# Batch 1's work in another order on four queues, and no filler products on TensorE at the start

**Profiler page.** One profiled execution on the slowest core, in us unless ns is written; L12 is line 12 of the kernel. 1 busy time (PEld: TensorE's weight loads), 2 busy tenths in 40 slices (PEclk: granted clock), 3 DMA queues, 4 the chain that ended last, 5 costly groups with the idle time before them and its releaser, 6 DMA issues.

```text
span 944.8 us, 13584 instructions
## 1 busy us (share of the span) xinstructions
PE 932.2 (99%) x4205; PEld 747.2 (79%) x4205; DVE 805.3 (85%) x1184; ACT 274.4 (29%) x343; POOL 440.5 (47%) x613
## 2 busy tenths in 40 slices
PE   8999999999999999999999999999999999999997
PEld 7577887878888787887878888787888878788785
DVE  7899979898888888887988888888888988888655
ACT  5534133132322413222241422313232231323211
POOL 3354444644445463454555346355444536446022
PEclk9999999999999999999999999999999999999999
DMA  9974567658565674856758475764847566475331
GB/s 324 338 284 156 187 171 227 189 136 241 155 219 138 204 207 117 237 140 217 178 161 233 118 236 139 236 168 137 242 144 224 138 217 190 121 233 146 94 85 64
DMA packets 98994, 174.56 MB, mean 185 GB/s; under 512 B 11552, under 2 KB 50464, under 8 KB 95008
## 3 DMA queue, kind: packets, MB, share of 16 engines
q0 software_dynamic: 22976, 66.07, 29.1%
q1 hardware_dynamic: 44032, 91.87, 28.0%
q10 hardware_dynamic: 31968, 16.39, 5.9%
HBM read 141.54 MB, written 32.75 MB: 184 GB/s over the span
## 4 chain that ended last, share of the span: by engine, by line
PE 86%; DVE 7%; DMA 3%; issue 1%; ACT 1%; SPq 1%; ACTq 0%; DVEq 0%; POOL 0%; POOLq 0%
PE hid_ps L1502 22%; PE hid_ps L1503 21%; PE hid_ps L1504 21%; PE o_ps L1603 3%; PE o_ps L1601 3%; PE made_ps L1603 3%; PE made_ps L1601 3%; PE made_ps L1602 3%; PE o_ps L1602 3%; PE made_ps L1454 1%; DMA h_turned<-y_sb 1%; DMA keep<-int_W 1%; DVE v_ring L984 1%; DVE yst L1014 1%; DVE y_sb L1011 1%
## 5 line engine op out<-in xcount | busy, mean ns | idle before, releaser
L1502 PE MATMUL hid_ps<-cat_hi,w_hi 128*128 128x512 f32 x1008 | 396.6, 393 | 1.1 <-DVE cat_lo L989 1.1
L1503 PE MATMUL hid_ps<-cat_lo,w_hi 128*128 128x512 f32 x1008 | 392.7, 390 | 0.0
L1504 PE MATMUL hid_ps<-cat_hi,w_lo 128*128 128x512 f32 x1008 | 392.3, 389 | 0.0
L1502 PEld LDWEIGHTS hid_ps<-cat_hi,w_hi 128*128 128x128 f32 x1008 | 189.1, 188 | 50.9 <-issue 11.1
L1504 PEld LDWEIGHTS hid_ps<-cat_hi,w_lo 128*128 128x128 f32 x1008 | 189.2, 188 | 40.1
L1503 PEld LDWEIGHTS hid_ps<-cat_lo,w_hi 128*128 128x128 f32 x1008 | 189.2, 188 | 38.2
L553 POOL DMA_INDIRECT pw_rows<-pw,path_now x64 | 89.3, 1396 | 114.2 <-DVE y_sb L1030 98.4
L560 POOL DMA_INDIRECT pw_rows<-cp,class_now x64 | 87.7, 1371 | 41.8 <-DVE y_sb L1005 24.8
L740 ACT ACTIVATE cat_hi<-v_ring 128x1024 fp32r<-128x1024 f32 x64 | 66.7, 1060 | 134.2 <-issue 83.2
L574 POOL DMA_DIRECT2D r_sb<-x x60 | 56.9, 949 | 98.8 <-DVE r_sb L1093 92.7
L766 ACT ACTIVATE z_sb<-hid_ps,batch_bias 128x512 f32<-128x512 f32 x64 | 43.9, 689 | 169.8 <-PE hid_ps L1504 168.2
(11 more groups left out here) (179 smaller groups left out, 1366.8 us busy)
## 6 DMA issues: line engine op xcount, KB each, us to landing
x_sb<-xp SPq DMA_DIRECT2D x16, 1024.0 KB, 5.1
out<-r_sb SPq DMA_DIRECT2D x63, 256.0 KB, 2.0
xc<-xT SPq DMA_DIRECT2D x15, 1024.0 KB, 8.6
h_turned<-y_sb ACTq DMA_DIRECT2D x60, 256.0 KB
r_sb<-x POOLq DMA_DIRECT2D x60, 256.0 KB, 4.3
v_ring<-h_turned SPq DMA_DIRECT2D x60, 256.0 KB, 2.8
stats_bc<-token_stats SPq DMA_DIRECT2D x120, 64.0 KB
ids_sb<-ids SPq DMA_DIRECT2D x16, 256.0 KB, 5.2
```

Source lines behind the costliest of these rows:

```text
L1502: pe.matmul(acc, w1_hi[:, k, cols], hi, start=start, stop=False)
L1503: pe.matmul(acc, w1_hi[:, k, cols], lo, start=False, stop=False)
L1504: return pe.matmul(acc, w1_lo[:, k, cols], hi, start=False, stop=stop)
```

**Timings so far.**

| what | value |
|---|---|
| median of 3 runs | 945.82 us (945.7 to 946.86) |
| the profiled execution's own time | 946.53 us |
| its span | 944.8 us |
| TensorE busy | 932.2 us (99%) |
| VectorE busy | 805.3 us (85%) |
| GpSimd busy | 440.5 us (47%) |
| ScalarE busy | 274.4 us (29%) |
| mean granted TensorE clock | 0.997 |

**Task.**

```python
def _ln(x, g, b):
    m = jnp.mean(x, axis=-1, keepdims=True)
    v = jnp.mean((x - m) ** 2, axis=-1, keepdims=True)
    return (x - m) * jax.lax.rsqrt(v + EPS) * g + b

def _mlp_ln(s, W1, b1, W2, b2, g, b):
    return _ln(jax.nn.silu(s @ W1 + b1) @ W2 + b2, g, b)

h = _ln(_ln(x, pw_g[pathway_ids], pw_b[pathway_ids]), cp_g[compartment_ids], cp_b[compartment_ids])
t = _ln(x, tm_g[time_steps], tm_b[time_steps])
m, n, r = (x + _mlp_ln(state, ...)[:, None, :] for state in (memory, noise, resource))
s = _ln(x, ms_g[scale_type], ms_b[scale_type])
w = jax.nn.softmax(aw)
cat = jnp.concatenate([w[0] * h, w[1] * t, w[2] * m, w[3] * n, w[4] * r, w[5] * s], axis=-1)
out = x + _mlp_ln(cat, int_W1, int_b1, int_W2, int_b2, int_g, int_be)
```

**Patch.** It drops both groups of filler products from TensorE's first chunk. In the chunk of batch 1 it moves batch 2's work: on ScalarE and VectorE the first pair of x's blocks of batch 2 goes ahead of batch 1's h blocks, and on VectorE the third tile's output statistics go there too, while `scaled_next` comes after the fourth tile's statistics. On SyncE's queue the store of the statistics is split from the broadcast; for batches 0 and 1 it is issued ahead of the reads of h. The loop's order is kept as it was.

```diff
-WARM = (18, 8)
@@ SyncE
-            def spread_stats(b):
+            def stats_write(b):
                 sp.wait_ge(pack_turned, b)
                 sp.dma_start(stats_dram, pack_rows[:, :]).then_inc(stats_out, 16)
+
+            def spread_stats(b):
                 sp.wait_ge(stats_out, 16 * b)
@@ SyncE, chunk
+                if isinstance(b, int) and b < 2:
+                    stats_write(b + 1)
                 if not first:
                     h_read(b, 0)
                     h_read(b, 1)
+                if not (isinstance(b, int) and b < 2 or last):
+                    stats_write(b + 1)
                 if not last:
                     spread_stats(b + 1)
@@ ScalarE, chunk
+                if first:
+                    x_high(b + 1, 0)
                 h_high(b, 0)
                 h_high(b, 1)
                 if not last:
-                    x_high(b + 1, 0)
+                    if not first:
+                        x_high(b + 1, 0)
                     x_high(b + 1, 1)
@@ VectorE, chunk
+                if first:
+                    x_low(b + 1, 0)
+                    out_stats(b - 1, 2)
                 h_low(b, 0)
                 h_low(b, 1)
+                if not (first or last):
+                    x_low(b + 1, 0)
+                if not first:
+                    out_stats(b - 1, 2)
                 if not last:
-                    x_low(b + 1, 0)
-                out_stats(b - 1, 2)
-                if not last:
-                    onehots(b + 1)
+                    onehot_next(b + 1)
+                if not (first or last):
+                    scaled_next(b + 1)
                 out_sum(b - 1, 2)
                 if not last:
                     y_add(b + 1, 0)
                     x_low(b + 1, 1)
                 out_stats(b - 1, 3)
+                if first:
+                    scaled_next(b + 1)
                 if not last:
                     centre(b + 1)
@@ TensorE
-            def warm(n):
-                for i in range(n):
-                    pe.matmul(mean_ps[:, 0:P], sel_all, sel_all, start=True, stop=True)
             def first_chunk():
                 pe.wait_ge(sel_ready, 1)
-                warm(WARM[0])
                 x_high_part(0)
                 x_low_part(0)
-                warm(WARM[1])
                 x_high_part(1)
                 x_low_part(1)
                 mean_first()
```

More of the change, by code:

```diff
@@ L941, in scaled_first @@
                                          ALU.is_equal, ALU.mult).then_inc(scaled_ready, 1)
-            def onehots(b):
-                onehot_next(b)
-                scaled_next(b)
             def onehot_next(b):
```

**Estimate beforehand.** TensorE was taken to bound the kernel, busy 932.2 of 944.8 us. With 0 for the start and 1.1 us of waiting removed, 945.82 - 1.1 = 944.7 us; predicted 944.8 us, range 943.4 to 947.2 us.

**Effect.** The edit hardly moved the run time (-0.13%).

The changed kernel takes 945.26 us (median of 22 runs, 945.06 to 945.79), against 946.62 us (median of 22 runs, 945.7 to 948.61) of the kernel before, timed beside it: a ratio of 0.9987, 95% interval 0.9982 to 0.9993, so 0.13% faster. The profiled execution took 945.68 us, its span is 943.9 us, 0.9 us shorter than before. The runs also lie closer together: 0.7 us from the fastest to the slowest, against 2.9 us.

A forecast was written before the change was run, and what follows sets the result against it.

The forecast's parts named there:

- The sum: Whole kernel: TensorE's wait at batch 2's first t and s pair goes, no later wait returns it; 945.82 - 1.1 = 944.7 us.
- Why VectorE was late: Batch 1, 120 to 130 us: VectorE, busy only 6.24 of 10 us, stands at the statistics' broadcast and enters batch 2 late.
- How much VectorE regains: Batch 1 into batch 2: the new order regains 3.8 us on VectorE, more than TensorE's 1.09 us wait.
- The start: Blocks 0 and 1: fillers buy nothing, 3.4 us at half speed stays, block 1 starts 0.84 us earlier but loses it again.
- Sum for the start: 0.: Start of the kernel: dropping the fillers neither gains nor costs time, 0 us in sum.
- The feared slow case: Blocks 1 and 2 at half speed after new gaps: 944.7 + 4.1 = 948.8 us; chance of slower 0.18.

**Why the prediction was right, and where it was not.**

The cause of the gain is that VectorE no longer stands in batch 1's chunk for data that come back from DRAM. In the kernel before it stood there 4.6 us in all, entered batch 2 late, and TensorE, which is busy for 99% of the span, stood 1.09 us for it. With the new orders of ScalarE and VectorE alone the kernel took 945.30 us, a ratio of 0.9982 (interval 0.9973 to 0.9991), as much as the whole change; with the early store of the statistics alone it took 945.67 us, a ratio of 0.9987 (0.9978 to 0.9996). With its fillers alone dropped it took 947.5 us, a ratio of 1.0005 (0.9994 to 1.0016): no gain.

- **The sum.** Forecast were 1.1 us less than 945.82 us, 0.12%; measured were 0.13% less (0.07 to 0.18%), 945.26 us. The 1.09 us wait is gone from the trace, and no later wait took it back. This step held. The time itself owes something to luck: the base of the sum was the median of 3 runs, 0.8 us under that of the 22 runs, 946.62 us, and the difference of the medians came out 0.26 us larger than forecast, so the two errors partly cancel.
- **Why VectorE was late.** The prediction put its whole gap of 3.8 us between 120 and 130 us down to the broadcast of the statistics, as its own reading. That step failed for more than half of the gap. The waits of the kernel before are 2.0 us for the statistics, of which 1.2 us lie ahead of 130 us, and ahead of them 2.3 + 0.3 us for h's blocks, which come back from DRAM and are rounded by ScalarE. The change treats both: x's low half and output statistics move ahead of h, `scaled_next` moves behind the fourth tile. Either part alone took TensorE's wait away: with the early store alone VectorE was 0.14 us ahead of TensorE in the trace, with the engines' orders alone 1.54 us.
- **How much VectorE regains.** 3.8 us were claimed, the pair came 152.74 - 150.33 = 2.4 us earlier. More than 1.09 us was needed, so the size did not matter.
- **The start.** It was forecast that block 0 waits for ScalarE's weights, that its first products run at the lower rate, that block 1 begins 0.84 us earlier (0.9 us measured), and that the mean's product takes this back; all held in the trace of the changed kernel. The 3.4 us at half speed stayed too, by the starts of the products: block 0's first eight took 13.83 - 10.28 = 3.55 us, 3.37 us before. The reason given for the lower rate, that TensorE has fallen to its lower clock after 2.34 us of idling and the fillers buy nothing, did not hold in general: it rested on one execution. In the four other traces with fillers block 0's four products took about 1.2 us, after 2.46 to 2.98 us of idling; in the three without them 2.04 or 2.05 us. It is worth nothing all the same: in those four traces with fillers, too, block 1 stands for its weights and begins at 15.3 to 15.4 us, as without them. Only in the profiled execution of the kernel before did it begin at 16.34 us.
- **"Sum for the start: 0."** This holds for TensorE up to 84 us, within 0.14 us, and not beyond. In all three traces without fillers the statistics of batch 1 take 4.7 to 4.9 us from store to broadcast, in the five traces with them 3.1 to 3.8 us, and VectorE stands 1.3 to 1.5 us for them instead of 0.4 us at most. In the new order that costs TensorE 0.14 to 0.16 us. In the old order, without fillers, TensorE's two waits at batch 2's pairs came to 1.45 + 1.22 = 2.7 us instead of 1.09 us. So the traces show a small price for dropping the fillers, which the new orders hide; the interval of the whole times does not resolve it.
- **The feared slow case**, TensorE's lower clock in blocks 1 and 2 after the new gaps, did not come: block 1's four products took 1.21 us. Its price was set a little low: of the slow blocks 1.3 us were to be absorbed ahead of the mean's product, but the rows give 0.84 + 0.26 = 1.1 us.

The closer runs go with the same cause. The four kernels with the new orders on ScalarE and VectorE spread over 0.2 to 0.7 us from the fastest run to the slowest, the four with the old orders over 1.5 us and more; with the engines' orders alone it was 0.26 us. In the old order a transfer that lands late is passed on to TensorE: with batch 2's statistics delayed by a second store the old order lost 0.28% (0.18 to 0.39%). The changed kernel with the same delay still took 945.3 us, but there the early store took the delay up, and the broadcast came only 0.36 us later. What VectorE's order does by itself is shown with the engines' orders alone: the broadcast came at 122.91 us, as in the kernel before, and VectorE had no wait for it. That the medians differ by 1.36 us and the two profiled executions by only 0.85 us comes mainly from the one of the changed kernel, which took 0.42 us longer than its median.

Why the statistics land later without fillers is not settled. What the traces show is that one of the two instruction queues moves its 0.02 MB transfers: with fillers they fall at 50 to 56 and at 74 to 76 us, without them at 62 to 64 and at 78 to 90 us. Dropping the fillers alone, which changes only TensorE's program, is enough for it. In the Trainium skill, "Runtime: NRT & Kernel Launch", section "Instruction fetch mechanics", an engine's instructions are said to be refilled in 16 KiB blocks over a DMA queue of its own; nine transfers of 0.15 MB in all on that queue agree. With fewer instructions ahead of it TensorE would come to the end of a block later, and between 62 and 64 us the move puts a transfer just ahead of the store, which is issued at 66.6 us. That this makes the store late was argued from the traces and not tested.

**What to carry to other kernels.**

A busy engine that stands 1 us somewhere is best followed back through the engine that feeds it: list all waits of that feeder in the stage, since two waits in a row can add up to one gap. In a fixed order of work, put what is ready ahead of what returns from memory, until the feeder is ahead by more than the transfers scatter; the gain then shows in the spread of the runs as well as in the median. And compare more than one execution before calling a filler useless or needed.

**What the runs showed of the hardware.**

- A wait of TensorE can be paid twice. In one trace (batch 2's statistics delayed, old order), after two waits of 1.81 and 1.22 us close behind each other, the granted clock was 0.66 in the mean of 5 us, part of them at the level of 1.2 GHz, and eight products took 0.43 us each instead of 0.23 us. With waits of 1.45 and 1.22 us in almost the same places (fillers dropped, old order) the clock stayed at 1.00.
- The granted clock's rows can miss a lower rate at the start of an execution. In the kernel after, they say 1.00 between 10 and 15 us, while four products took 2.05 us, against 1.2 us for the same ones in four other traces; the kernel before shows 0.50 from 11 to 13 us beside 2.08 us. The products' durations are the surer sign. The Trainium skill, "TensorE: Matmul & The Clock Gate", warns in "Seeing it yourself" that the clock's trace events were seen to be unreliable; these rows agree.
- A change in one engine's program can show in a place that does not wait for it. With 52 recorded matmuls fewer on TensorE before 17 us, a 16 KB store of SyncE's queue some 50 us behind them took 4.7 to 4.9 us until the broadcast behind it was issued, in all three traces without them, and 3.1 to 3.8 us in the five with them. Why is open.
